# Small-head attentions with exponentials by half banks and masks sent maximum by maximum; L2a reordered; experts' output one tile sooner

**Trace summary.** How to read it: one execution, slowest core, us unless ns; L and a number is a source line. 1 busy time by engine, 2 the same in 40 slices (tenths; PEclk the granted TensorE clock), 3 DMA queues, 4 the chain that set the end, 5 groups by cost and what they waited for, 6 DMA issues and landing times. The chain is left out here.

```text
span 1965.4 us, 37376 instructions
## 1 busy us (share of the span) xinstructions
PE 1714.1 (87%) x13971; PEld 1340.3 (68%) x13974; DVE 1181.5 (60%) x2340; ACT 923.4 (47%) x1876; POOL 443.7 (23%) x497
## 2 busy tenths in 40 slices
PE   7977746789999899977677879999999997999898
PEld 4766633568999755643467746777777776888666
DVE  3676678555555612225664478888888865666632
ACT  2344466345556512112144256666767654555432
POOL 1020010023333131221300124544545431000200
PEclk9999977899999999998789889999999998999999
DMA  2020000400000182221000000110101103111000
GB/s 98 3 89 3 4 29 9 132 17 25 24 24 24 40 340 38 47 32 61 14 1 3 25 25 18 33 32 24 32 24 32 30 11 120 33 32 32 1 1 22
DMA packets 27104, 77.86 MB, mean 40 GB/s; under 512 B 2928, under 2 KB 14832, under 8 KB 24560
## 3 DMA queue, kind: packets, MB, share of 16 engines
q1 hardware_dynamic: 22912, 71.17, 10.6%
q0 software_dynamic: 4080, 5.13, 1.7%
HBM read 63.01 MB, written 13.28 MB: 39 GB/s over the span
## 5 line engine op out<-in xcount | busy, mean ns | idle before, releaser
L2463 DVE SCALAR_TENSOR_TENSOR arena<-bank,arena 128x508 f32<-128x508 f32 (+2 forms) x204 | 151.5, 743 | 27.6 <-ACT arena L2459 15.6
L217 PE MATMUL bank<-const 128*128 128x256 f32 (+1 forms) x244 | 102.2, 533 | 37.0 <-PEq L65 37.0
L2589 PE MATMUL bank<-L3a_wo,L3a_y_gated 128*128 128x256 f32 x512 | 123.9, 386 | 0.0
L2817 DVE TENSOR_TENSOR L3a_decays<-L3a_decays,L3a_cb_masked 128x512 f32<-128x512 f32 x128 | 94.7, 802 | 43.5 <-ACT L3a_decays L2701 43.5
L2701 ACT ACTIVATE L3a_decays<-bank 128x512 f32<-128x512 f32 x128 | 66.1, 602 | 97.2 <-PE bank L2563 97.2
L2616 PE MATMUL bank<-L3a_xnT_high,L3a_w_high 128*128 128x512 f32 x256 | 105.8, 413 | 1.5 <-ACT L3a_decays L2701 1.5
L2589 PEld LDWEIGHTS bank<-L3a_wo,L3a_y_gated 128*128 128x128 f32 x512 | 92.4, 190 | 17.5 <-issue 7.3
L2616 PE MATMUL bank<-L3a_xnT_high,L3a_w_low 128*128 128x512 f32 x256 | 99.9, 390 | 0.0
L2616 PE MATMUL bank<-L3a_xnT_low,L3a_w_high 128*128 128x512 f32 x256 | 99.7, 389 | 0.0
L217 PEld LDWEIGHTS bank<-const 128*128 128x128 f32 x244 | 44.1, 208 | 63.8 <-issue 63.8
L1879 PE MATMUL bank<-L1f_experts,xnT 128*128 x184 | 84.5, 603 | 2.4 <-DVE xnT L1981 2.4
(11 more groups left out here) (592 smaller groups left out, 4709.0 us busy)
## 6 DMA issues: line engine op xcount, KB each, us to landing
arena<-in_L3p SPq DMA_DIRECT2D x32, 388.0 KB, 3.0
L1f_experts<-in_L1f SPq DMA_DIRECT2D x8, 1536.0 KB, 17.5
arena<-in_L1x SPq DMA_DIRECT2D x18, 384.0 KB, 3.0
arena<-in_L3x SPq DMA_DIRECT2D x18, 384.0 KB, 3.1
arena<-in_L0f SPq DMA_DIRECT2D x1, 4224.0 KB, 13.6
arena<-in_L3f SPq DMA_DIRECT2D x1, 4055.0 KB, 12.3
rows_sent<-L1a_blank SPq DMA_DIRECT2D x1, 2967.0 KB, 12.1
xnT<-rows_sent SPq DMA_DIRECT2D x23, 129.0 KB, 2.0
```

What stands on the lines that cost most here:

```text
L217: self.nc.tensor.matmul(self.k.ps[bank][:, 0:width], self.k.ident, self.k.const[:, 0:width], start=True, stop=True)
L2463: return nc.vector.scalar_tensor_tensor(dst[:, :, d:], psum[:, :, 0:P - d], wcol, dst[:, :, d:], ALU.mult, ALU.add)
L2589: mm = nc.tensor.matmul(ps[g // 2][:, (g % 2) * C:(g % 2 + 1) * C], yg[:, o, g * P:(g + 1) * P], wo[:, o, :], start=False, stop=False, ski ...
L2817: nc.vector.tensor_tensor(d, d, cbm[:, 4 * half:4 * half + 4, :].rearrange("p b t -> p (b t)"), ALU.mult).then_inc(S["dec_ready"], 1)
```

**Starting point.**

| | before |
|---|---|
| time, median of 3 runs | 1964.93 us (1964.28 to 1967.31) |
| time of the profiled execution | 1967.18 us |
| its span | 1965.4 us, 37376 instructions |
| busy, share of the span | PE 87%, PEld 68%, DVE 60%, ACT 47%, POOL 23% |
| L0a's steps, 47 to 105 us | PE busy 51.09 us of 58, granted clock 0.99 |
| L0x's steps, 160 to 254 us | PE 74.52 us of 94, 0.97 |
| L1f's tiles, 740 to 888 us | PE 131.03 us of 148, 0.96 |
| L2a, 888 to 962 us | PE 51.05 us of 74, DVE 44.48, 0.79 |
| L2x's steps, 1024 to 1095 us | PE 57.39 us of 71, 0.95 |

**Computes.**

```python
# L0a: causal self attention, 16 heads of 16; L0x: 32 heads of 8, keys from the context
w = softmax(einsum('bqhd,bkhd->bhqk', q, k) * scale)        # L0a: upper triangle masked
x = x + einsum('bhqk,bkhd->bqhd', w, v).reshape(b, n, 256) @ Wout + bout
# L2x: 16 heads of 16; keys 0..111 and keys 112..127 are two softmaxes whose outputs are added
ctx = _attn(q, k_main, v_main) + _attn(q, k_dca, v_dca)
# L1f: 8 experts, 2 of them for each token
out = sum over e of  weights[:, e:e+1] * ((silu(x @ w1[e]) * (x @ w3[e])) @ w2[e])
# L2a: linear attention with decay; phi(z) = elu(z) + 1
running_kv, running_ksum = _decay_scan(k * v, decay, init), _decay_scan(k, decay, init)
den = clip(sum over a head of (q * running_ksum), 1e-6)
out = (q * running_kv / den) @ w_out
# L3x: cross attention with 16 wide heads behind the same layer norm
```

**Modification.**

- The exponentials of a step: M banks in one instruction each, the others in two halves of 256, all first halves ahead of the second ones. The outputs (values) go in two parts, each behind its half of the exponentials.
- The second masks of L0a leave bank by bank as the maxima become ready, ahead of the turned maximum, instead of behind it.
- The normalisation follows M steps later instead of one (this differs in L2x alone).
- L1f: turned hidden rows come ahead of the next tile's hidden matmuls, and the output follows one tile sooner.
- L2a: the next unit's minima come behind the sums of the present one; GpSimd's products wait for DVE's products; the reciprocal becomes exp(-ln(den)) on ScalarE; the table of functions is named ahead.
- L3x's layer norm has no idle matmuls.

```diff
--- before.py
+++ after.py
@@ -122,8 +122,8 @@
 
     BY_ACT, BY_DVE = (0, 1, 2, 6), (3, 4, 5, 7)
 
-    def __init__(self, k, st, halves=None, turned=True):
-        self.k, self.nc, self.halves, self.turned = k, k.nc, halves, turned
+    def __init__(self, k, st, halves=None, turned=True, busy=True):
+        self.k, self.nc, self.halves, self.turned, self.busy = k, k.nc, halves, turned, busy
         self.s_stats, self.s_mv, self.s_std = st.sem("ln_stats"), st.sem("ln_mean_var"), st.sem("ln_std")
         self.s_rstd, self.s_nbias = st.sem("ln_rstd"), st.sem("ln_bias")
         self.s_xn = [st.sem(f"ln_xn_by_{n}") for n in ("act", "dve")]
@@ -219,12 +219,13 @@
 
     def tensor(self, pe):
         nc, k = self.nc, self.k
-        self.idle(pe, 2)
+        if self.busy:
+            self.idle(pe, 2)
         for h in range(2):
             for j in range(4):
                 b = 4 * h + j
                 by_dve = b in self.BY_DVE
-                if j:
+                if j and self.busy:
                     self.idle(pe, 1, C)
                 pe.wait_ge(self.s_xn[by_dve], (self.BY_DVE if by_dve else self.BY_ACT).index(b) + 1)
                 for kc in range(KC):
@@ -394,14 +395,13 @@
                     mm.then_inc(self.s_s, 1)
 
     def turn_max(self, pe, s):
-        pe.wait_ge(self.s_mx, 4 * s + 4)
+        for r in range(4):
+            pe.wait_ge(self.s_mx, 4 * s + r + 1)
+            if self.causal:
+                self.mask(s, r, 1)
         self.nc.tensor.transpose(self.bank(s + 1, 3)[:, 0:P], self.mx[:, :], self.k.ident).then_inc(self.s_mTp, 1)
 
     def turned_scores(self, pe, s):
-        pe.wait_ge(self.s_mx, 4 * s + 4)
-        if self.causal:
-            for r in range(4):
-                self.mask(s, r, 1)
         for slot in range(4):
             c, e = self.place(s, slot)
             for r in range(4):
@@ -429,17 +429,18 @@
 
     def values(self, pe, s):
         b = s // self.per
-        pe.wait_ge(self.s_exp, 4 * s + 4)
-        chunks = range(KC) if self.per == 1 else (s % 2,)
-        for c in chunks:
+        for half in range(2):
+            pe.wait_ge(self.s_exp, (8 - self.M) * s + (4, 8 - self.M)[half])
+            c = half if self.per == 1 else s % 2
             for m in range(self.M):
                 for bank, at, w in self.outputs(s, c, m):
-                    for e in range(self.E):
-                        slot = c * self.E + e if self.per == 1 else e
+                    for slot in (2 * half, 2 * half + 1):
+                        e = slot % self.E
+                        first = e == 0 and (w or self.per == 1)
                         for r in range(4):
                             g = slice(32 * r, 32 * r + 32)
                             lhsT = self.v[:, m, b, c, e, g] if w else self.ones[:, m, e, :]
-                            mm = self.nc.tensor.matmul(bank[g, at], lhsT, self.pT[:, r, slot, :], start=(e == 0),
+                            mm = self.nc.tensor.matmul(bank[g, at], lhsT, self.pT[:, r, slot, :], start=first,
                                                        stop=(e == self.E - 1), skip_group_check=True)
         mm.then_inc(self.s_o, 1)
 
@@ -494,8 +495,13 @@
     def exponent(self, act, s):
         for r in range(4):
             act.wait_ge(self.s_t, 4 * s + r + 1)
-            self.nc.scalar.activation(self.pT[:, r, :, :].rearrange("p i t -> p (i t)"), self.bank(s, r)[:, :],
-                                      ACT.Exp, scale=self.scale).then_inc(self.s_exp, 1)
+            self.exponent_of(s, r, 0, 4 if r < self.M else 2)
+        for r in range(self.M, 4):
+            self.exponent_of(s, r, 2, 4)
+
+    def exponent_of(self, s, r, a, b):
+        self.nc.scalar.activation(self.pT[:, r, a:b, :].rearrange("p i t -> p (i t)"),
+                                  self.bank(s, r)[:, a * P:b * P], ACT.Exp, scale=self.scale).then_inc(self.s_exp, 1)
 
     def copy_out(self, act, s):
 
@@ -576,13 +582,13 @@
     def dve(self, dve, between=lambda: None):
         x = self.k.x
         dve.wait_ge(self.s_set, self.sets)
-        for s in range(self.NS + 1):
+        for s in range(self.NS + self.M):
             if s < self.NS:
                 self.maxima(dve, s)
             if s == 0:
                 between()
-            if s:
-                self.normalise(dve, s - 1)
+            if s >= self.M:
+                self.normalise(dve, s - self.M)
         if self.turned:
             for n in (1, 3):
                 dve.wait_ge(self.s_onp, n + 1)
@@ -1901,16 +1907,16 @@
 
                 first = {}
                 turn(0)
-                for t in range(NT + 2):
+                for t in range(NT + 1):
+                    if t:
+                        turn_hidden(t - 1)
                     if t < NT:
                         first[t] = pe.value_load(owner[0:1, t:t + 1], min_val=0, max_val=(E - 1) * W)
                         hidden(t, first[t])
-                    if 0 < t <= NT:
-                        turn_hidden(t - 1)
                     if t + 1 < NT:
                         turn(t + 1)
-                    if t >= 2:
-                        output(t - 2, first[t - 2])
+                    if t:
+                        output(t - 1, first[t - 1])
 
             @block.scalar
             def _(act):
@@ -1966,7 +1972,7 @@
                 step(nc.vector.tensor_tensor(reached[:, :, :], along(w["tile_no"], E), over(first_tile, NT), ALU.is_ge))
                 step(nc.vector.tensor_reduce(owner_f[:, :], reached[:, :, :], AX.X, ALU.add))
                 nc.vector.tensor_scalar(owner[:, :], owner_f[:, :], -1.0, float(W), ALU.add, ALU.mult).then_inc(s_owner, 1)
-                for t in range(-1, NT + 2):
+                for t in range(-1, NT + 1):
                     if 0 <= t < NT:
                         dve.wait_ge(s_silu, t + 1)
                         dve.wait_ge(s_u, t + 1)
@@ -1985,13 +1991,13 @@
                         own, src = (t + 1) % 5, rows_in[:, (t + 1) % 3, :]
                         nc.vector.tensor_copy(gate[:, own:own + 1], src[:, C + 1:C + 2])
                         nc.vector.tensor_copy(token[:, own:own + 1], src[:, C:C + 1]).then_inc(s_meta, 1)
-                    if t >= 2:
-                        dve.wait_ge(s_y, t - 1)
-                        if t >= 5:
-                            dve.wait_ge(s_added, (t - 4) * 16)
-                        dve.wait_ge(s_meta, t - 1)
-                        own = (t - 2) % 5
-                        nc.vector.tensor_scalar(y[:, (t - 2) % 3, :], ps[6 + t % 2][:, 0:C], gate[:, own:own + 1], None,
+                    if t >= 1:
+                        dve.wait_ge(s_y, t)
+                        if t >= 4:
+                            dve.wait_ge(s_added, (t - 3) * 16)
+                        dve.wait_ge(s_meta, t)
+                        own = (t - 1) % 5
+                        nc.vector.tensor_scalar(y[:, (t - 1) % 3, :], ps[6 + (t - 1) % 2][:, 0:C], gate[:, own:own + 1], None,
                                                 ALU.mult).then_inc(s_yc, 1)
 
 
@@ -2021,8 +2027,8 @@
         s_o, s_y, s_dve = st.sem("o_ready"), st.sem("y_ready"), st.sem("dve_step")
         gather, spread = (w[n].rearrange("p (u n) -> p u n", u=4) for n in ("gather", "spread"))
         den, rec = st.sb("den", [P, HALF]), st.sb("rec", [P, HALF])
-        s_kvs, s_dec, s_decays, s_num, s_rec, s_spread = (st.sem(n) for n in (
-            "kv_summed", "decay_ready", "decays_set", "numerators", "reciprocals", "spread"))
+        s_kvs, s_dec, s_decays, s_num, s_rec, s_spread, s_log = (st.sem(n) for n in (
+            "kv_summed", "decay_ready", "decays_set", "numerators", "reciprocals", "spread", "den_logs"))
         ln = Norm(k, st)
         with nc.Block() as block:
 
@@ -2042,6 +2048,7 @@
 
                 for c in range(KC):
                     pool.wait_ge(s_kvs, c + 1)
+                    pool.wait_ge(s_qks, 2 * c + 2)
                     nc.gpsimd.tensor_tensor(kv[:, c, :], q[:, c, :], kvsum[:, c, :], ALU.mult).then_inc(s_num, 1)
 
             @block.tensor
@@ -2083,11 +2090,16 @@
             @block.scalar
             def _(act):
                 ln.scalar(act)
+                nc.scalar.preload_act_table_set("natural_log_exp_and_others")
                 act.wait_ge(s_w, 16)
                 nc.scalar.activation(ed[:, :], decay, ACT.Exp, scale=-1.0).then_inc(s_ed, 1)
                 for u in range(4):
                     act.wait_ge(s_neg, 2 * (u + 1))
                     nc.scalar.activation(expd[:, u % 2, :], neg[:, u % 2, :], ACT.Exp).then_inc(s_exp, 1)
+                act.wait_ge(s_rec, 1)
+                nc.scalar.activation(den[:, :], den[:, :], ACT.Ln).then_inc(s_log, 1)
+                act.wait_ge(s_log, 1)
+                nc.scalar.activation(rec[:, :], den[:, :], ACT.Exp, scale=-1.0).then_inc(s_rec, 1)
 
             @block.vector
             def _(dve):
@@ -2110,8 +2122,6 @@
                 for u in range(4):
```

(8 more changed lines are left out.)

**Effect.** Run time went down by 1.8%.

The changed kernel takes 1930.47 us (median of 4 runs, 1927.46 to 1932.79) against 1964.61 us (4 runs, 1961.21 to 1967.31): a ratio of 0.9824, 95% interval 0.9808 to 0.9841, or 34 us less. The profiled execution took 1931.94 us.

The account below looks back on a forecast made before the run. No engine is full where the change acts; stages run at the pace of a serial ring. Gains 7 + 4.5 + 9 + 11 + 4 + 0.5 = 36 us, less 2 for joints, give 1931 us, range 1922 to 1942.

Parts of the forecast that it names:

- L0x, a smaller gain than the shortened wait: In L0x, halving three of four exponentials starts outputs some 0.6 us sooner; 0.45 us a step, 15 steps, 7 us.
- L0a, the masks: In L0a, three masks issued into PE's 0.67 us wait for the maxima shorten the ring: 7 steps, 4.5 us.
- L2x, two parts: In L2x, deferring the normalisation removes PE's 0.75 us wait, half exponentials give some 0.5 more: 1.3 us, 7 steps, 9 us.
- L2a, one sum for three parts: In L2a, PE hardly stops for q, products take about 0.7 us, the reciprocal about 1.5: 11 us for the whole.
- The experts: At the experts' end in L1f, outputs one tile sooner take one addition out of the tail: 4 us.
- L3x without idle matmuls: In L3x, perhaps 1 us gained from earlier transposes, or lost to a lower clock; 0.5 in the sum.
- The step that failed: Gains of L0a and L0x counted as step gain times steps: 7 steps, 4.5 us, and 15 steps, 7 us.
- the forecast of 36: Whole kernel: 7 + 4.5 + 9 + 11 + 4 + 0.5 = 36 us gained, before 2 off for joints.
- The rival: Slower, about 1971 us: ScalarE's added instructions lengthen L0x and L0a rings (19 us lost), L2a's exponentials exposed; chance 0.02.
- The other half of that forecast: In L2a, exposed exponentials cost what the earlier q gives back; part of the slower case, about 1971 us, chance 0.02.

**Why the prediction held, and which of its steps did not.**

The prediction was 1931 us with a range of 1922 to 1942; 1930.47 us were measured.

**The main cause.** Three attentions worked in rings (PE, DVE and ScalarE wait for one another in turn, step after step) in which PE stood still in every step, and the change shortened each ring; L2a lost two waits of PE, a stall of DVE and a slow reciprocal. The attentions gave 24.7 us (7.0 in L0a, 8.7 in L0x, 9.0 in L2x), L2a 10.7 and the experts 3.6. The largest single part is the exponentials by halves: with those alone put back to whole banks the kernel took 1941.23 us, 10.8 us more (8.4 if each is set against the kernel before that was timed beside it). Some 4 of the 24.7 us are no shorter ring but a higher clock level at the ends of the three stages (below).

**L0x, a smaller gain than the shortened wait.** The prediction said that halving would let outputs begin 0.6 us sooner, but that the maxima would end last then, so a step would give 0.45 us. PE's wait went from 1.19 to 0.55 us, a wait of 0.38 us for the maxima came in (on the weight load of the turned maximum), and a step went from 5.84 to 5.39 us. With whole exponentials the 1.19 us wait and the step were back. Waiting for the maxima bank by bank has a price here, where no mask fills the waits: with one wait in place of four a step took 5.33 us and the stage 134.88 us instead of 136.43.

**L0a, the masks.** The prediction put the step's gain at about 0.67 us, the wait for the maxima that three masks could fill. 7.57 became 6.93 us, and with the masks alone put back the wait was 0.67 us again and the stage 4.2 us longer.

**L2x, two parts.** The prediction summed the wait of 0.75 us, which the later normalisation takes away, and half a microsecond from the halves, 1.3 us a step; 1.24 were measured (8.41 to 7.17). With whole exponentials and the later normalisation a step took 7.59 us, so the two parts gave 0.82 and 0.42. They are not independent, though: with the halves but without the deferral of the normalisation a step took 8.60 us, more than the 8.41 us before the change, since the ring then passes through ScalarE's inverse, the normalisation and the maxima, which the halves push later. With whole exponentials and the deferral kept, the stage was still 5.0 us shorter than before. That the stage gave 9.0 us where 9 were forecast is luck in part: the last outputs began after 1.71 us of wait instead of 2.13 and took 3.7 us instead of 5.3, about 2 us that no step explains, while the first turned maximum came 0.8 us later and the first step gave only 0.2.

**L2a, one sum for three parts.** The prediction took 11 us for the whole: PE no longer waiting for q, products of DVE without GpSimd beside them, and the reciprocal. 10.7 us came. With the old order put back 4.7 us went; with GpSimd free to start early, 3.6 us; the time from the start of den's clip on DVE to the matmuls that read the reciprocal fell from 4.13 us (944.94 to 949.07) to 2.06 us (917.14 to 919.20); no run undid the reciprocal alone. These add up to 10.3. The prediction halved the 3.42 us of a pair of products into 1.71 each; one takes 0.67 and the other 2.83 (below), with the same sum. The exposed exponentials, 1.12 us of wait for DVE at a unit, cost PE nothing in its 48 matmuls, which run in one stretch; at the fourth unit the wait lies on DVE's way to den, for which PE then stands, and is part of the price of the new order.

**The experts.** One addition of 4.5 us was to leave the tail, 4 us in all; the stage fell by 3.6, and its last addition started 3.4 us sooner. This was read from the traces before and after; no run undid this part.

**L3x without idle matmuls.** The prediction left open whether earlier transposes or a lower clock would win, and put 0.5 us into the sum. Both came: the transposes ended 7.1 us after the stage's start instead of 9.8, and the eight matmuls behind them took 5.09 us instead of 3.70, with a granted clock of 0.69 instead of 1.00. The stage took 216.88 us, but four more kernels without idle matmuls took 216.86 to 219.98, and one with them 218.49; so its 1.7 us are not shown to be the change's.

**The step that failed: the ends of L0a and L0x.** The sum multiplied a step's gain by the number of steps and left out the last step, in which no next scores cover the exponentials. PE waited 2.13 us there before and 1.50 after, 0.6 us more of gain in each stage. And the outputs behind that wait had run in part at the lower clock level before: in L0x 3.42 us at a granted clock of 0.53, where the changed kernel needed 1.89 us at 1.00; in L0a 2.84 us at 0.64, where it needed 1.89 at 1.00. So 4.5 us were forecast for L0a and 7.0 came, 7 for L0x and 8.7 came; in L0a another 0.8 us lies ahead of the first outputs, and why is open. Whether the shorter wait keeps the clock up is not shown. With whole exponentials the wait was 2.13 us again in all three attentions, and the outputs behind it ran at 1.00 in L0a and L0x and at 0.71 in L2x; in the five kernels with halves, where the wait was 1.50 to 1.71 us, they took 1.9 to 2.0 us in L0a and L0x and 3.7 us in L2x, against 5.3 before.

**What the sum did not have: L3a.** An untouched stage took 4.1 us more, and this hid most of the 4.8 us by which the touched stages exceeded the forecast of 36; so that 1930.47 us came so close to 1931 is luck in part. Windows of the second ten microseconds of L3a, before, after and with whole exponentials (length, busy time and count of PE, PEld, DVE, ACT, POOL, then granted clock, DMA share, GB/s):

```profile
1142.18:1152.18 10.00, 9.25 (x37) 5.07 (x36) 7.86 (x10) 6.90 (x14) 2.51 (x8) 1.00 0.01 2
```

```profile
1104.55:1114.55 10.00, 10.00 (x32) 5.99 (x32) 7.40 (x9) 4.58 (x7) 1.92 (x6) 0.66 0.00 0
```

```profile
1114.58:1124.58 10.00, 9.26 (x37) 5.08 (x36) 7.85 (x10) 6.89 (x14) 2.50 (x8) 1.00 0.00 1
```

The changed kernel had a granted clock of 0.66 there and its first products with the decays came 59.8 us after the stage's start rather than 57.4; with whole exponentials it had 1.00. The kernel with the masks alone put back had 0.66 as well and took 497.26 us in L3a, as the changed one did; the five kernels with 1.00 there, the one before among them, took 493.15 to 494.91 us. So 2.3 to 4.1 us of that stage go with the clock level near its start; no run sets that level by itself. Why it falls in some kernels and not in others stays open: PE had the same work ahead of it in this stage in all of them.

**The rival.** Slower needed three more ScalarE instructions a step to cost 0.8 us. They cost 0.20 us (2.06 to 2.26 us), and behind the first half of the outputs. The other half of that forecast, L2a's exposed exponentials, cost 1.12 us at one unit, where the earlier q gave back more: with the old order the stage was 4.7 us longer.

**What to carry to other kernels.**

In a ring of engines, look for the second longest chain before cutting the longest: in L0x the maxima took over after 0.45 of 0.64 us, and in L2x the halves paid in the steps only because the normalisation was moved off the ring as well. Work that is due later anyway (a mask, a normalisation) is best put where its engine waits or behind what the ring needs; a wait split up without work to put between costs time (0.06 us a step in L0x). Count the first and last step of a pipeline by themselves, and compare stage by stage: an untouched stage that moved by 4 us would otherwise have been booked on the change.

**What the runs showed of the hardware that was not expected.**

**DVE and GpSimd on SBUF.** The slow products of L2a are not both slow. Line of the products, and of GpSimd's product, with GpSimd free to start early (minimum, median, maximum in ns):

```profile
L2142 DVE TENSOR_TENSOR L2a_kk<-L2a_q,L2a_ksum x4: 665/1749/2833, 899.4 to 914.5; 128x512 f32<-128x512 f32 x4
```

```profile
L2051 POOL TENSOR_TENSOR L2a_kv<-L2a_q,L2a_kvsum x2: 2702/2704/2707, 899.6 to 914.1; 128x1024 f32<-128x1024 f32 x2
```

In each pair one takes 0.67 us and the other 2.83; the pair, from 913.93, ends at 917.35, some 0.55 us behind GpSimd's, which ends at 916.80. GpSimd's takes 2.70 us, and 2.35 us in the changed kernel, where it starts behind both. There it stands from 901.67 to 904.02 beside DVE operations that have an operand in PSUM, and these take 0.68 and 0.69 us as ever. The Trainium skill, page "SBUF — State Buffer", section "SBUF: two separate sides", says that DVE, with two SBUF inputs, and GpSimd exclude one another for a whole instruction when the GpSimd one reads SBUF too, and the one that starts first goes ahead; the trace agrees: 2.83 us beside GpSimd, 0.67 us without.

**The same wait, two clock levels.** Behind a wait of 2.13 us at the end of L0x, PE's 64 output matmuls took 3.42 us before and 1.88 us with whole exponentials. The row before from the timeline, and then windows over these matmuls, before and with whole exponentials; then the changed kernel's row and window, behind its shorter wait; last the windows over the last outputs of L2x, before and with whole exponentials (the granted clock is the first value behind POOL's):

```profile
250.34 1.93 PE L442 MATMUL bank<-L0x_pT,L0x_v 128*32 128x128 f32 x32 [2.13 <-ACT L0x_pT L497]
```

```profile
250.34:253.76 3.42, 3.42 (x64) 2.95 (x64) 0.00 (x0) 0.00 (x0) 0.00 (x0) 0.53 0.02 5
```

```profile
244.20:246.08 1.88, 1.88 (x64) 1.68 (x64) 0.00 (x0) 0.00 (x0) 0.00 (x0) 1.00 0.03 9
```

```profile
236.84 0.64 PE L443 MATMUL bank<-L0x_pT,L0x_v 128*32 128x128 f32 x16 [1.49 <-ACT L0x_pT L503]
```

```profile
236.84:238.73 1.89, 1.89 (x65) 1.67 (x65) 0.00 (x0) 0.78 (x3) 0.00 (x0) 1.00 0.03 9
```

```profile
1085.62:1090.93 5.31, 5.31 (x129) 5.11 (x129) 1.12 (x2) 0.46 (x1) 0.00 (x0) 0.68 0.02 3
```

```profile
1059.47:1064.52 5.05, 5.05 (x129) 4.64 (x129) 1.12 (x2) 0.46 (x1) 0.00 (x0) 0.71 0.01 3
```

0.53 is close to the lower level, 1.2 of 2.4 GHz; 1.00 is the higher one. One length of idle time of PE was thus followed by either level, so a single trace does not tell whether a wait of this length costs its own 2.13 us or, as in L0x before, 1.5 us more.
